# Decay attention scores from stacked 12-bit parts of the queries and keys, with the modulation inside the attention phase

### What does this kernel compute?

```python
mod = (_silu(c) @ wmod).reshape(16, 6, 1, 128)           # sa, ca, ga, sb, cb, gb
h = _layernorm(x) * (1 + ca) + sa
# in _L0_attn_ref(h):
x_n = _ln(h)
phi_q, phi_k = elu(x_n @ q_w + q_b) + 1, elu(x_n @ k_w + k_b) + 1
lam = max(sigmoid(x_n @ dec_w + dec_b), 1e-8)
# out_i = sum_j prod_{t in (min(i,j), max(i,j)]} lam_t * (phi_q_i . phi_k_j) v_j, over the sum of the same weights
h = h + attn @ o_w + o_b ;  h = h + gelu(_ln(h) @ f1_w + f1_b) @ f2_w + f2_b
x = x + ga * h
# then: x = x + gb * node_chain(_layernorm(x) * (1 + cb) + sb)
```

### What does the change do?

- The scores' queries and keys are split into a high part (the word with its lowest 12 bits cleared) and the rest, and 18 transfers a batch copy the parts into stacks: 12 for the queries, 6 for the keys. A stack has 3 blocks of 16 rows (2 heads of 8 features), one stack for each parity of the head pair, at rows 0 and 64. The scores of a unit are two matmuls in FP32R words over 48 rows, each with 256 columns. The masks and their 8 VectorE instructions a batch go.
- A unit now covers two chunks and two heads; `diff` is 2 + 2 matmuls of 256 columns, with a negated copy of the cumulated sums (`less`) made by VectorE; `intra` handles two units at once, with the same matmuls.
- x has a second buffer, which is loaded as soon as the batch before in the lane has made h; x is loaded once more for the residual at the end.
- The modulation's steps stand at the start of the attention phase, and some weights are loaded there without being waited for until they are used.
- Several buffers share memory to make room, weights of q, k and the decay are brought into another order of features, and the order of the steps (STARTS) is new.

```diff
...
-HALF = 39.045
+HALF = 40.505
...
+        x, new_x = two("x", [P, CH, D]), two("new_x", [P, CH, D])
...
+        absd, dec = two("absd", [P, 2, T]), two("dec", [P, 2, T])
+        xn, hn = ([absd[p][:, i, :].rearrange("p (c n) -> p c n", c=CH) for p in range(2)] for i in range(2))
+        cumr = [dec[p][0:96, 1, :] for p in range(2)]
+        h, hob = (two(n, [P, CH, D]) for n in ("h", "hob"))
...
-        qm = two("qm", [P, LR, T])
-        km3 = two("km", [P, LR - 1, T])
-        km = [[km3[p][:, 0, :], km3[p][:, 1, :], km3[p][:, 2, :], llrep[p][:].rearrange("p c h k -> p (c h k)")] for p in range(2)]
-        absd, dec = two("absd", [P, 2, T]), two("dec", [P, 2, T])
+        qp, kp = sb("qp", [P, 2, T]), sb("kp", [P, 2, T])
+        qst, kst = two("qst", [P, LR, 2, T]), two("kst", [P, LR, T])
...
-            + [(f"mask{n}{m}", [f"mask{n}{m}"]) for n in "qk" for m in blocks] + [(f"at{i}", [f"at{i}"]) for i in units]
+            + [("ll", ["ll", "ll3", "llrep"]), ("cum", ["ct1", "ct2", "ct3", "ct4", "ct5"]), ("kfb", ["kf", "kb"])]
+            + [(f"split{n}", [f"{n}high", f"{n}low"]) for n in "qk"] + [(f"at{i}", [f"at{i}"]) for i in units]
...
+            def rows_of(it, p):
+                b = it * 2 + p
+                return a["x"][bass.ds(b, 1)].rearrange("a (c p) n -> (a p) c n", p=P), mod_rows[bass.ds(b, 1), 0:3 * D].rearrange("a (k n) -> a k n", k=3)
             def s_load(it, p):
-                b = it * 2 + p
+                batch, gains = rows_of(it, p)
+                sync.wait_ge(G.sem[p], G.at("h", it - 1, p))
+                sync.dma_start(new_x[p][:], batch).then_inc(x_loaded[p], 16)
+                sync.dma_start(modb[p][:, 0:2, :], gains[:, 0:2, :].broadcast_to([P, 2, D])).then_inc(x_loaded[p], 16)
+            def s_again(it, p):
+                batch, gains = rows_of(it, p)
                 sync.wait_ge(G.sem[p], G.all(it, p))
-                sync.dma_start(x[p][:], a["x"][bass.ds(b, 1)].rearrange("a (c p) n -> (a p) c n", p=P)).then_inc(x_loaded[p], 16)
-                sync.dma_start(modb[p][:], mod_rows[bass.ds(b, 1), 0:3 * D].rearrange("a (k n) -> a k n", k=3).broadcast_to([P, 3, D])).then_inc(x_loaded[p], 16)
+                sync.dma_start(x[p][:], batch).then_inc(x_again[p], 16)
+                sync.dma_start(modb[p][:, 2:3, :], gains[:, 2:3, :].broadcast_to([P, 1, D])).then_inc(x_again[p], 16)
             def s_store(it, p):
                 b = it * 2 + p
                 sync.wait_ge(G.sem[p], G.at("xo", it, p))
-                sync.dma_start(x_mid[bass.ds(b, 1)].rearrange("a (c p) n -> (a p) c n", p=P), xn[p][:]).then_inc(x_stored[p], 16)
-            run(sync, [("load", s_load), ("store", s_store)])
+                sync.dma_start(x_mid[bass.ds(b, 1)].rearrange("a (c p) n -> (a p) c n", p=P), xn[p]).then_inc(x_stored[p], 16)
+            def s_stackq(it, p):
+                sync.wait_ge(V.sem[p], V.at("qlow", it, p))
+                for g in range(2):
+                    for m in range(2):
+                        for i, part in enumerate(Q_PART):
+                            row = 64 * g + 2 * LK * i + LK * m
+                            sync.dma_start(qst[p][row:row + LK, :, m, :], qp[64 * g + 32 * m:64 * g + 32 * m + 32, part, :]).then_inc(q_stacked, 16)
+            def s_stackk(it, p):
+                sync.wait_ge(V.sem[p], V.at("klow", it, p))
+                for g in range(2):
+                    for i, part in enumerate(K_PART):
+                        row = 64 * g + 2 * LK * i
+                        sync.dma_start(kst[p][row:row + 2 * LK], kp[64 * g:64 * g + 64, part, :]).then_inc(k_stacked, 16)
+            run(sync, [("load", s_load), ("again", s_again), ("stackq", s_stackq), ("stackk", s_stackk), ("store", s_store)])
...
-            def mask_queries(it, p, m):
-                ve.wait_ge(G.sem[p], G.at("phiq", it, p))
-                ve.tensor_scalar(qm[p][:, m, :], phiq[p][:], placemask[:, m:m + 1], None, ALU.mult).then_inc(V.sig(p, f"maskq{m}"), 1)
-            def mask_keys(it, p, r):
-                ve.wait_ge(G.sem[p], G.at("phik", it, p))
-                if r == LR - 1:
-                    ve.wait_ge(M.sem[p], M.at(last(M, ["ce1", "ce2"]), it, p))
-                ve.tensor_scalar(km[p][r], phik[p][:], rowmask[:, r:r + 1], None, ALU.mult).then_inc(V.sig(p, f"maskk{r}"), 1)
+            def split(it, p, n, whole, parts, stacked, copies):
+                ve.wait_ge(G.sem[p], G.at(f"phi{n}", it, p))
+                ve.wait_ge(stacked, it * (2 * copies) + p * copies + 16)
+                ve.tensor_scalar(parts[:, 0, :].bitcast(INT32), whole[p][:].bitcast(INT32), -4096, None, ALU.bitwise_and).then_inc(V.sig(p, f"{n}high"), 1)
+                ve.wait_ge(V.sem[p], V.at(f"{n}high", it, p))
+                ve.tensor_tensor(parts[:, 1, :], whole[p][:], parts[:, 0, :], ALU.subtract).then_inc(V.sig(p, f"{n}low"), 1)
+            def s_splitq(it, p):
+                split(it, p, "q", phiq, qp, q_stacked, Q_COPIES)
+            def s_splitk(it, p):
+                split(it, p, "k", phik, kp, k_stacked, K_COPIES)
...
             def unturned(it, p, r):
-                ac.wait_ge(M.sem[p], M.at(f"intra{2 * CH * r + 2 * CH - 1}", it, p))
-                ac.activation(un[p][:], bank(p, 2), ACT.Copy).then_inc(S.sig(p, f"un{r}"), 1)
+                ac.wait_ge(M.sem[p], M.at(f"intra{4 * r + 3}", it, p))
+                ac.activation(un[p], bank(p, 2), ACT.Copy).then_inc(S.sig(p, f"un{r}"), 1)
...
+            def of_unit(i):
+                r, first, g = i // 4, i % 4 // 2 * 2, i % 2
+                return r, g, [slice(c * P, (c + 1) * P) for c in (first, first + 1)]
             def diff(it, p, i):
-                r, cs = i // CH, slice(i % CH * P, (i % CH + 1) * P)
+                r, g, chunks = of_unit(i)
+                both = slice(chunks[0].start, chunks[1].stop)
                 if i:
                     pe.wait_ge(S.sem[p], S.at(f"abs{i - 1}", it, p))
                 else:
                     pe.wait_ge(V.sem[p], V.at("kb", it, p))
-                for m in blocks:
-                    pe.matmul(bank(p, 3)[:, m * P:(m + 1) * P], pick[:, LR * r + m, :], cum3[p][:, cs], start=(m == 0), stop=False, skip_group_check=True)
-                pe.matmul(bank(p, 3), cum3[p][:, cs], unpick[:, LR * r:LR * r + LR, :].rearrange("k m t -> k (m t)"),
-                          start=False, stop=True, skip_group_check=True).then_inc(M.sig(p, f"diff{i}"), 1)
+                out = bank(p, 3).rearrange("p (c m t) -> p c m t", c=2, m=2)
+                for m in range(2):
+                    pe.matmul(out[:, :, m, :], pick[:, LR * (2 * g + m) + r, :], cum3[p][:, both].rearrange("k (c t) -> k c t", c=2),
+                              start=(m == 0), stop=False, skip_group_check=True)
+                for c, cs in enumerate(chunks):
+                    ins = pe.matmul(out[:, c], less[p][:, cs], pick[:].rearrange("k (m r) t -> k r m t", r=LR)[:, r, 2 * g:2 * g + 2],
+                                    start=False, stop=True, skip_group_check=True)
+                ins.then_inc(M.sig(p, f"diff{i}"), 1)
             def scores(it, p, i):
-                r, cs = i // CH, slice(i % CH * P, (i % CH + 1) * P)
+                r, g, chunks = of_unit(i)
+                if i == 0:
+                    pe.wait_ge(q_stacked, it * (2 * Q_COPIES) + (p + 1) * Q_COPIES + 16)
+                    pe.wait_ge(k_stacked, it * (2 * K_COPIES) + (p + 1) * K_COPIES + 16)
                 if i < 2:
-                    pe.wait_ge(V.sem[p], V.at(last(V, ["s3", "r0"] + [f"maskq{m}" for m in blocks]), it, p))
+                    pe.wait_ge(V.sem[p], V.at(last(V, ["s3", "r0"]), it, p))
                 else:
                     pe.wait_ge(V.sem[p], V.at(f"at{i - 2}", it, p))
-                pe.wait_ge(V.sem[p], V.at(f"maskk{r}", it, p))
-                pe.matmul(bank(p, i % 2).rearrange("p (m t) -> p m t", m=LR), km[p][r][:, cs], qm[p][:, :, cs], start=True, stop=True).then_inc(M.sig(p, f"scores{i}"), 1)
+                rows_in = slice(64 * g, 64 * g + 2 * LK * PARTS)
+                for c, cs in enumerate(chunks):
+                    ins = pe.matmul(bank(p, i % 2)[:, 2 * P * c:2 * P * c + 2 * P].rearrange("p (m t) -> p m t", m=2),
+                                    kst[p][rows_in, r, cs].bitcast(FP32R), qst[p][rows_in, r, :, cs].bitcast(FP32R), start=True, stop=True)
+                ins.then_inc(M.sig(p, f"scores{i}"), 1)
...
-            def intra(it, p, i):
-                r, c = i // CH, i % CH
-                pe.wait_ge(V.sem[p], V.at(f"at{i}", it, p))
-                for m in blocks:
-                    at_slot = 2 * place(LR * r + m) + 1 - r % 2
-                    ins = pe.matmul(bank(p, 2)[32 * m:32 * m + 32, c * P:(c + 1) * P], vaug[p][:, c, at_slot:at_slot + 2, :].rearrange("p z w -> p (z w)"),
-                                    at[p][:, i % FC, m * P:(m + 1) * P], start=False, stop=True, skip_group_check=True)
```

(125 more changed lines are left out.)

75 lines of the change are left out of this document (40 added, 35 removed), and 31 rows, old and new, of the table STARTS.

### What does the profiler show before the change?

How to read it: one execution, slowest core, us unless ns; L and a number is a source line. 1 busy time by engine, 2 the same in 40 slices (tenths; PEclk the granted TensorE clock), 3 DMA queues, 4 the chain that set the end, 5 groups by cost and what they waited for, 6 DMA issues and landing times.

```text
span 3798.0 us, 76821 instructions
## 1 busy us (share of the span) xinstructions
PE 3505.4 (92%) x22284; PEld 1580.5 (42%) x22284; DVE 2880.3 (76%) x5857; ACT 2720.7 (72%) x4962; POOL 1429.4 (38%) x1236
## 2 busy tenths in 40 slices
PE   3898988989649999999999999999999999999997
PEld 2555555555424333333333333333333333333333
DVE  3656566566337888888788888878888888888884
ACT  1655555555416888888788888878888888888886
POOL 2333333333233333345433334543343444333432
PEclk9999999999857999999899999999999999999999
DMA  1000000000134443443334444443433444434331
GB/s 29 9 17 10 17 12 14 17 10 16 32 49 60 61 68 60 62 73 66 68 61 68 60 62 73 69 69 60 66 61 61 73 74 68 65 60 64 60 61 35
DMA packets 165189, 191.85 MB, mean 51 GB/s; under 512 B 34672, under 2 KB 89200, under 8 KB 164736
## 3 DMA queue, kind: packets, MB, share of 16 engines
q1 hardware_dynamic: 150784, 184.45, 29.6%
q10 hardware_dynamic: 13952, 1.87, 0.3%
HBM read 23.66 MB, written 8.44 MB: 8 GB/s over the span
## 4 chain that ended last, share of the span: by engine, by line
PE 60%; DVE 4%; ACT 3%; issue 3%; POOL 1%; DMA 0%; ACTq 0%; DVEq 0%; SPq 0%; POOLq 0%
PE b_ps L1473 23%; PE b_ps L1502 18%; PE b_ps L1455 5%; PE b_ps L1546 3%; DVE b_mx L1258 3%; PE b_ps L1554 2%; PE b_ps L1540 2%; PE b_ps L1526 2%; PE b_ps L1533 2%; ACT b_nrows L1394 1%; ACT b_prob L1362 1%; PE b_ps L1510 1%; PE b_ps L1487 1%; ACT b_xi L1341 1%; DVE b_nm L1266 0%
## 5 line engine op out<-in xcount | busy, mean ns | idle before, releaser
L1258 DVE TENSOR_REDUCE b_mx<-b_ps 128x1 f32<-128x512 f32 x3072 | 1956.3, 684 | 341.2 <-PE b_ps L1473 316.2
L1362 ACT ACTIVATE b_prob<-b_ps 128x512 f32<-128x512 f32 x3072 | 1661.5, 595 | 310.4 <-PE b_ps L1487 300.9
L1473 PE MATMUL b_ps<-b_kst,b_qst 48*128 48x512 f32 x3072 | 1152.4, 455 | 39.8 <-DVE b_mx L1258 25.7
L1487 PE MATMUL b_ps<-b_qst,b_kst 50*128 50x512 f32 x3072 | 1150.5, 451 | 2.6 <-ACT b_prob L1362 2.6
L1473 PEld LDWEIGHTS b_ps<-b_kst,b_qst 48*128 48x128 f32 x3072 | 474.0, 188 | 910.6 <-DVE b_mx L1258 722.9
L1502 PE MATMUL b_ps<-b_prob,b_vaug 128*32 128x512 f32 x6144 | 829.3, 612 | 0.0
L1169 POOL TENSOR_TENSOR b_qp<-b_qf,b_splitter 128x512 f32<-128x512 f32 x96 | 100.0, 1041 | 1079.8 <-ACT b_qf L1378 1079.8
L1487 PEld LDWEIGHTS b_ps<-b_qst,b_kst 50*128 50x128 f32 x3072 | 476.5, 186 | 20.3 <-ACT b_prob L1362 14.3
L555 DVE TENSOR_TENSOR a_hidden<-a_ps,a_dec 128x512 f32<-128x512 f32 x256 | 174.8, 690 | 237.1 <-PE a_ps L753 136.1
L633 ACT ACTIVATE a_absd<-a_ps 128x512 f32<-128x512 f32 x256 | 152.5, 596 | 225.4 <-PE a_ps L742 203.7
L1502 PEld LDWEIGHTS b_ps<-b_prob,b_vaug 128*32 128x32 f32 x6144 | 121.3, 108 | 270.9 <-issue 178.8
(11 more groups left out here) (215 smaller groups left out, 4748.1 us busy)
## 6 DMA issues: line engine op xcount, KB each, us to landing
b_kst<-b_kp SPq DMA_DIRECT2D x576, 128.0 KB, 4.4
b_qst<-b_qp SPq DMA_DIRECT2D x576, 128.0 KB, 4.3
a_x<-in_x SPq DMA_DIRECT2D x16, 256.0 KB, 3.0
x_mid<-a_xn SPq DMA_DIRECT2D x16, 256.0 KB, 2.3
b_xi<-x_mid SPq DMA_DIRECT2D x16, 256.0 KB, 2.8
b_xo<-x_mid SPq DMA_DIRECT2D x16, 256.0 KB, 2.7
out<-b_hx SPq DMA_DIRECT2D x16, 256.0 KB, 2.3
a_modb<-mod_rows SPq DMA_DIRECT2D x16, 192.0 KB, 3.4
```

The lines of the kernel that those rows point to most:

```text
L1258: ve.tensor_reduce(mx[s % 2][:, k // CH, k % CH:k % CH + 1], s1_bank[(PAIRS * s + k) % SRING], AX.X, ALU.max).then_inc(max_done.sem, 1)
L1362: ac.activation(prob[n % PRING][:, k % 4, :], s2_bank[(PAIRS * s + k) % SRING], ACT.Exp).then_inc(exp_done.sem, 1)
L1473: pe.matmul(s1_bank[(PAIRS * s + k) % SRING], qst[s % RING][rows, h % 4, c * P:(c + 1) * P].bitcast(FP32R), kst[s % RING][rows, h % 4, :]. ...
L1487: pe.matmul(s2_bank[(PAIRS * s + k) % SRING], kst[s % RING][rows, j, c * P:(c + 1) * P].bitcast(FP32R), qst[s % RING][rows, j, :].bitcast( ...
```

### What were the times without the change?

| what | value |
| --- | --- |
| time, median of three (lowest to highest) | 3799.9 us (3798.93 to 3812.18) |
| time of the profiled execution | 3799.78 us |
| its span in the trace | 3798.0 us |
| last store of the attention phase issued at | 1031.64 us |
| busy over the span: PE, DVE, ACT, POOL | 92%, 76%, 72%, 38% |

### What was expected?

The prediction took TensorE to set the pace of the attention phase, its unit loop the largest block; -90 us units, +24 us stacks and -15 us start gave about -81 us, so 3715 us, between 3650 and 3775 us.

### Did it help?

The edit cost 1.9% of the run time.

The changed kernel takes 3871.21 us (median of four, 3856.93 to 3883.74) against 3799.41 us for the kernel before: a ratio of 1.0189, 95% interval 1.016 to 1.0219, so it is slower by about 72 us.

A forecast was written before the change was run, and what follows sets the result against it.

The forecast's parts named there:

- a new unit: Unit loop of the attention phase: 1.5 us a unit against 1.85 us before, over 16 units and 16 batches.
- The saving of single-pass scores: Attention unit loop: TensorE freed of some 0.55 us a unit, of which 0.35 us becomes time, 90 us in all.
- The stacks: 18 transfers a batch delay the scores some 11 us after the split; 1.5 us a batch exposed, 24 us lost.
- The strongest way to the other side: Stacks' 11 us stand fully in each batch: 176 us against 105 us gained, 3870 us; slower given chance 0.07.
- The start: First 100 us: folding the modulation in and waiting for fewer weights should bring some 15 us, an estimate.

### Why was the prediction wrong?

The prediction was 3715 us, from 90 us saved in the units, 24 us lost to the stacks and 15 us saved at the start. The measured time is 3871.21 us.

**The main cause.** The new scores use 48 of TensorE's 128 rows, and once the clock has fallen TensorE stays at half clock through the run of units that follows. The trace shows 0.50 for 23 to 28 us of each batch of about 63 us, with TensorE recorded busy for 18.96 of 19 us in the batch looked at, and a mean clock of 0.77 in the middle of the attention phase against 0.97 before. Each of these stretches ends behind six FP32 matmuls over 128 rows that multiply the states. With the same transfers, order, columns and passes, but scores taken over all 128 rows, the clock was 0.90 and the kernel took 3753.88 us: 117 us less, and faster than the kernel before (ratio 0.9869, 0.9837 to 0.9901). Taking 48 of 128 rows in the old order, with BF16 scores, made the kernel slower, from 3686.15 to 3718.38 us.

**The step that failed.** The prediction put a new unit (the scores of 512 columns with what belongs to them) at 1.5 us. It took this price from stretches of the kernel before at a granted clock of 0.98 to 1.00, and never asked whether the units would run at that clock. At full clock the figure was good: a unit took 1.37 us there. At half clock it took 1.89 us, more than the 1.85 us of the unit before, and most of the units ran at half clock (104 of 164 between 180 and 820 us, by the 0.6 us of their first matmuls in place of 0.4 us). The missing term, about 7 us a batch by the last stores (1088.44 - 980.97 = 107.5 us for 16 batches), is larger than the whole gain that was forecast.

**The saving of single-pass scores** was right in kind and too small: with BF16 scores alone in the kernel before, 112.6 us went, where 90 us were forecast.

**The stacks** were put at 24 us, and leaving out the transfers and their waits gave 36.1 us. The prediction let the scores begin 11 us after the split, with 0.37 us an issue; in the batch looked at they began 19 us after the first issue (528.06 - 508.71), and the 18 issues took 12.5 us. The strongest way to the other side was forecast as the stacks' full wait in each batch, which gave 3870 us. The measured time lies there by luck, not for that reason: TensorE waited 1.4 us a batch for the stacks, and without any transfer the kernel still took 3835.11 us.

**The start** was put at 15 us of saving. TensorE begins the first transposes of the attention phase at 43.28 us in place of 54.04 us, 10.8 us earlier, so most of it came; but the first store is only 3.2 us earlier, and in between, from 60 to 150 us, the granted clock is 0.73 in place of 0.92. With the scores over 128 rows the first store was issued at 140.7 us, 11.4 us earlier than before.

**What was ruled out.** The first explanation after the result was that single-pass scores are too light to bring the clock back. With the heavier FP32 scores over the same 48 rows TensorE was busy for 23.93 of 24 us at half clock, and the kernel took 4022.76 us. The second was that TensorE's wait for the stacks does it. With that wait filled by FP32 matmuls the first scores ran at full clock, the clock fell some 3 us later in the batch looked at, and the time was 3885.88 us. A wait of 0.87 us on the first product was left, so that some wait starts the fall is not ruled out.

**The levels of the clock and the price of few rows.** The Trainium skill, page "TensorE: Matmul & The Clock Gate", section "What's actually happening", names two levels of the clock, 1.2 and 2.4 GHz, and says that "the default state is throttled, and activity releases the throttle". The trace agrees on the levels (0.50 and 1.00). But a stretch recorded as busy nearly without a gap is not enough to tell that the throttle is released, as 18.96 of 19 us at 0.50 show. The same page of the Trainium skill says under "Why this matters for your kernels" that one matmul over 32 rows takes as long as one over 128. The traces agree for 48 rows: 0.50 us for two, and 0.51 us for two over 128 rows, both at full clock.

**What stays open.** The terms don't add up to the last microsecond: 3799.4 less 112.6 for the single-pass scores, plus 117 for the rows and 36 for the stacks, gives 3840 us, and 3871 were measured. Of the 31 us left, 18.9 us lie in the node chain, 11.6 us of them in its end at half clock; the others, with the start, were not taken apart. What makes the clock fall is open. Few rows alone don't: the node chain's scores over 48 and 50 rows run side by side at a clock of 1.00, and a stretch of its end, with scores over 50 rows and none beside them, ran 15.5 us at 1.00 in the kernel before and 26 us at 0.51 in the change. In the run over 128 rows the values change along with the rows, which hardly matters, as with stacks of ones over 48 rows the clock was 0.79; and the scores of two units no longer run side by side, which was not measured by itself. Why the new order makes the 48 rows dearer than the old one was not tried.

### What carries over to other kernels?

Before pricing a faster form of a matmul, look at the granted clock in the rows of the trace that the price comes from, and ask whether the new form will keep it. A matmul over 48 rows was no shorter here than one over all 128, and a loop of such scores left TensorE at half clock though it looked busy, until FP32 matmuls over all rows came by. A price read from another loop (here the node chain, where two kinds of such scores run side by side at full clock) need not hold in the new one. Where rows are free, zeros that fill them up may be worth a try (here this would need stacks that hold zeros for the other parity, which was not tried). When a busy share stays high after work was removed, read the clock column before the waits.

### What was not expected of the hardware?

- TensorE stayed at half clock for over 20 us while it was recorded busy without gaps: 18.96 of 19 us with single-pass and 23.93 of 24 us with FP32 scores, both over 48 rows. In the change all ten long stretches between 180 and 820 us ended within 6 us of six FP32 matmuls over 128 rows. With scores over 128 rows the clock was back about 3 us after the units ran without gaps.
- The same code at the end of the node chain, with scores over 50 rows, ran 15.5 us at full clock in one kernel and 26 us at half clock in the other, busy without gaps (26.00 of 26 us).
- Full speed ahead of the units did not hold: after 2.74 us of FP32 matmuls over 128 rows and no idle time before the first scores, the clock fell some 3 us into units with scores over 48 rows.
- Twelve transfers of 64 KB took 8.70 us to issue on one queue and six of 128 KB 3.83 us; with 6.1 us to land, TensorE still waited only 1.84 us in the batch shown, because states, differences and the other lane's last layers lay in that time.
